# Stacked score rows with the part index innermost

**Trace summary.** One profiled execution on the slowest core, in us unless ns is written; L12 is line 12 of the kernel. 1 busy time (PEld: TensorE's weight loads), 2 busy tenths in 40 slices (PEclk: granted clock), 3 DMA queues, 4 the chain that ended last, 5 costly groups with the idle time before them and its releaser, 6 DMA issues. The chain is left out here.

```text
span 4240.8 us, 108288 instructions
## 1 busy us (share of the span) xinstructions
PE 3592.7 (85%) x32452; PEld 2892.1 (68%) x32453; DVE 2573.8 (61%) x5724; ACT 1710.2 (40%) x3522; POOL 1468.6 (35%) x2973
## 2 busy tenths in 40 slices
PE   5998993699899984888886599899999996579999
PEld 4666662589799973666664466667666674579998
DVE  4776767744344434776774467677676774964444
ACT  3554551133333332444453245454454543013333
POOL 2333337065233325555541333333332332501110
PEclk8999995599999996999998799999999998569999
DMA  8998984345222237999995789989999995433332
GB/s 120 147 146 131 145 126 149 119 97 114 71 75 76 75 88 138 169 166 163 171 153 96 87 115 116 117 109 119 107 117 115 113 117 85 143 97 93 95 93 85
DMA packets 719529, 493.82 MB, mean 116 GB/s; under 512 B 85082, under 2 KB 706522, under 8 KB 719338
## 3 DMA queue, kind: packets, MB, share of 16 engines
q1 hardware_dynamic: 683161, 438.57, 64.3%
q0 software_dynamic: 36176, 52.66, 5.0%
HBM read 192.79 MB, written 93.46 MB: 68 GB/s over the span
## 5 line engine op out<-in xcount | busy, mean ns | idle before, releaser
L539 ACT ACTIVATE mha_probs<-mha_ST 128x512 f32<-128x512 f32 x512 | 304.1, 594 | 384.4 <-PE mha_ST L414 382.1
L539 ACT ACTIVATE xattn_probs<-xattn_ST 128x512 f32<-128x512 f32 x512 | 303.9, 594 | 292.1 <-PE xattn_ST L414 291.4
L1567 DVE TENSOR_TENSOR experts_xT_lo<-experts_PX,experts_xT_hi 128x256 fp32r<-128x256 f32 x264 | 112.1, 424 | 481.8 <-ACT experts_xT_hi L1549 481.8
L1544 ACT ACTIVATE experts_hid<-experts_PH 128x512 f32<-128x512 f32 x264 | 157.9, 598 | 559.1 <-PE experts_PH L1504 559.1
L695 DVE TENSOR_REDUCE xattn_nmax<-xattn_S 128x4 f32<-128x512 f32 x512 | 346.4, 680 | 31.5 <-PE xattn_S L402 30.8
L695 DVE TENSOR_REDUCE mha_nmax<-mha_S 128x4 f32<-128x512 f32 x512 | 339.9, 681 | 31.8 <-PE mha_S L402 31.3
L1528 PE MATMUL experts_PY<-experts_wd_hi,experts_hT_hi 128*128 x1056 | 318.9, 302 | 0.1
L1528 PE MATMUL experts_PY<-experts_wd_lo,experts_hT_hi 128*128 x1056 | 297.5, 282 | 0.0
L1528 PE MATMUL experts_PY<-experts_wd_hi,experts_hT_lo 128*128 x1056 | 296.9, 281 | 0.0
L402 PE MATMUL mha_S<-mha_ks,mha_qs 96*128 96x128 bf16 x2048 | 214.5, 230 | 59.3 <-DMA mha_ks<-mha_k_parts 55.9
L414 PE MATMUL xattn_ST<-xattn_qs,xattn_ks 99*128 99x128 bf16 x2048 | 207.9, 225 | 63.3 <-DMA xattn_qs<-xattn_mT 63.3
(11 more groups left out here) (299 smaller groups left out, 10599.7 us busy)
## 6 DMA issues: line engine op xcount, KB each, us to landing
xattn_qs<-xattn_q_parts SPq DMA_DIRECT2D x384, 128.0 KB, 5.0
xattn_ks<-xattn_k_parts SPq DMA_DIRECT2D x384, 128.0 KB, 4.8
mha_qs<-mha_q_parts SPq DMA_DIRECT2D x384, 128.0 KB, 5.1
mha_ks<-mha_k_parts SPq DMA_DIRECT2D x384, 128.0 KB, 5.4
expert_rows_scratch<-experts_y_out SPq DMA_DIRECT2D x136, 128.0 KB, 1.9
xattn_ctx_in<-in_ctx SPq DMA_DIRECT2D x32, 512.0 KB, 5.6
x_scratch<-xattn_y_out SPq DMA_DIRECT2D x128, 128.0 KB, 4.9
route_x_in<-x_scratch SPq DMA_DIRECT2D x32, 512.0 KB, 4.5
```

Of the source, the lines that this page charges most:

```text
L539: act.activation(probs[:, i % 2, HB * j:HB * j + HB, :].rearrange("p h q -> p (h q)"), ST[j % 2][:, :], ACT.Exp, scale=float(HD) ** -0.5). ...
L1544: act.activation(hid[:, i % 2, :], PH[i % 2][:, :], ACT.Gelu).then_inc(gelu_done, 1)
L1567: dve.tensor_tensor(xT_lo[:, k, :, :].rearrange("p c t -> p (c t)"), PX[k][:, 0:D], xT_hi[:, k, :, :].rearrange("p c t -> p (c t)"), ALU.s ...
```

**Timings so far.**

| what | value |
|---|---|
| time, median of 3 runs | 4245.18 us (4237.62 to 4249.18) |
| span of the profiled execution | 4240.8 us |
| PE busy | 3592.7 us (85%) |
| PEld / DVE busy | 2892.1 us (68%) / 2573.8 us (61%) |
| ACT / POOL busy | 1710.2 us (40%) / 1468.6 us (35%) |
| SyncE's and ACT's DMA queue (q1) | 683161 packets, 438.57 MB, 64.3% of 16 engines |
| stacking copies | 1536 of 128 KB |
| first and last scores of the phases | 52.9 to 2282.0 us (two xattn phases), 2384.9 to 3556.0 us (mha) |

**Task.**

```python
q = (query @ Wq.T + bq).reshape(B, -1, 16, 16)      # 16 heads of 16
k = (key @ Wk.T + bk).reshape(B, -1, 16, 16)
v = (value @ Wv.T + bv).reshape(B, -1, 16, 16)
scores = jnp.einsum('bqhd,bkhd->bhqk', q, k) / np.sqrt(16)
probs = jax.nn.softmax(scores, axis=-1)
out = jnp.einsum('bhqk,bkhd->bqhd', probs, v).reshape(B, -1, 256)
return out @ Wo.T + bo
```

**Patch.** The row of a stacked element was 16 * s + d (s the combination, d the head dimension) and becomes 6 * d + s, for queries and keys alike. The source, the number of copies, their sizes and their order stay.

```diff
                         for s, part in enumerate(slots):
-                            sp.dma_start(tile[16 * s:16 * s + 16, m % 2, :, cols], parts[r][:, m % 2, :, part, cols]).then_inc(stacked[m % 2][half], 16)
+                            sp.dma_start(tile[s:ROWS:len(slots), m % 2, :, cols], parts[r][:, m % 2, :, part, cols]).then_inc(stacked[m % 2][half], 16)
```

**Estimate beforehand.** The prediction took TensorE to set the pace in the attention phases, with 146.4 us of transfer waits reachable; 60% of the remaining 130 us, 78 us, off 4245 gave 4167 us. It predicted 4168 us, range 4100 to 4238 us.

**After the run.** New time over old: 0.9629, so faster.

The changed kernel takes 4080.67 us, median of 4 runs (4076.02 to 4083.08), against 4241.4 us for the kernel before, median of 4 (4215.02 to 4249.18); the ratio is 0.9629 with a 95% interval of 0.9605 to 0.9653.

A forecast was written before the change was run, and what follows sets the result against it.

The forecast's parts named there:

- The write side: Stacking copies: sixteen engines writing sixteen neighbouring rows plausibly makes them slow; spread rows were expected to let copies through faster.
- the comparison behind it: A 128 KB stacking copy takes 5.4 us to land, a store of the same 128 KB to HBM 1.9 us.
- The rival: Stacking copies are slow for their 512-byte pieces or their reads: no change at all; within 0.3% given 0.18.
- The share of waits that goes: Score products' transfer waits in the attention phases: some 60% of the remaining 130 us goes, 78 us.
- one wait of 16.6 us: Among the 55.9 us of stacked-parts waits: too long for a queue of copies, so let stay.
- Nothing else on the path moves: Attention phases: beyond the 78 us of waits, no other change on the path; 4245 - 78 gives 4167 us.
- The maxima's waits: Score products' waits for negative maxima, 63.3 and 12.6 us: read as time behind stacking copies on the same queue.

**Why the prediction had the cause right and the size wrong.**

**The main cause.** In this kernel, copies that write sixteen neighbouring partitions get about 110 GB/s together, 1.2 us for a 128 KB copy that is issued every 0.66 us, so they queue up and TensorE waits for them. With rows six apart the copies run at 195 to 198 GB/s, the rate of issue, and land after 2.6 instead of 5.4 us (`mha_ks`); the score products' waits for transfers fell from 146.4 to 20.7 us, and the kernel from 4241.4 to 4080.67 us. With rows two apart instead, copies landed after 2.8 to 2.9 us and the kernel took 4097.22 us. With neighbouring rows kept and copies cut to a quarter of the columns, which leaves most stacked columns stale, 136.5 of the 158.8 us that the attention phases gained were gained as well, and with such short copies the row order made no difference mid-phase (TensorE busy 912.36 us with neighbouring rows and 913.00 us with rows six apart, in 950 us each). So it is the time that the copies take, not the order of rows in the products. The Trainium skill (SBUF — State Buffer, in the section on the DMA port swizzle) puts 16 neighbouring partitions on 4 of 16 ports and gives 104 GB/s as measured for them; the 109 to 113 GB/s here agree. That ports are what the rows share was not tested apart from how far they lie from each other.

**The write side was the right guess, but the comparison behind it did not show it.** The prediction set the 5.4 us of a stacking copy against 1.9 us for a store of the same size to HBM. That store runs in the experts' phase, with no stacking copies ahead of it; a store of 128 KB to HBM inside the attention phases took 4.9 us before and 2.0 us after. So 5.4 against 1.9 us measured the queue, which the DMA shares about 1 showed as well, and that the cause lay in the writes was a guess that came true. What shows it is the change: pieces of 512 bytes, their number and the reads stayed, and the packets' time fell from 64.3% to 41.0%. The rival, that the copies are slow for their pieces or their reads, is out.

**The share of waits that goes was too small.** Of 146.4 us the prediction left one wait of 16.6 us alone and took 60% of the rest, 78 us. Measured: 125.7 us went (146.4 to 20.7). The longest wait shrank too, 16.6 to 11.6 us. Of the 88 waits 83 were under 4 us, so copies that land 2.2 to 2.8 us sooner end most of them. An estimate wait by wait would have come closer: with 2.2 to 2.8 us taken off each, 40 to 29 us are left.

**Part of that was given back.** TensorE's idle time in the attention phases, from the first score product of each to the last, fell by 91.9 us only. Of the 125.7 us, 9.5 us lay ahead of these first products; inside the phases waits for transfers fell by 116.2 us (125.3 to 9.1), and idle time of every other kind grew by 24.3 us on balance. The transposition of the maxima's parts, which now waits for GpSimd, alone grew by 30.1 us (21.3 to 49.7 us in two phases, 9.8 to 11.5 us in the third). That 91.9 us lies near the 78 us of the prediction is luck: a share that was too small and a wait that was in no term nearly cancel.

**"Nothing else on the path moves" was the step that failed.** The prediction put the change of TensorE's busy time at nothing, without a reason. It fell by 66.9 us in the attention phases with the same products, 49.3 us of it in the last phase, where the granted clock went from 0.93 to 0.98. The 91.9 us of idle time, the 66.9 us of busy time and 8.0 us outside the phases make up the 166.8 us between the two spans (4240.8 and 4074.0 us); without the busy time the span would have been 4140.9 us, inside the predicted range of 4100 to 4238 us.

The clock's part has two sources. In the last phase before, 13 of the 15 waits for the keys' parts came with a fall to 1.2 GHz; after a wait of 1.93 us it stayed there for about 6 us. With the waits for transfers gone or shorter the falls at them went from 15 to 1, and the time lost to them from 46.2 to 2.5 us. In every kernel measured whose waits for transfers went, with rows two apart, with short copies and with both short copies and rows six apart, only the fall at the first wait of that phase was left. The second source is not a wait: a group of sixteen products of two columns each comes 16 times in the phase, and the clock fell behind 11 of them before and behind 6 after, 29.0 against 11.9 us lost. Why 6 is open. With the short copies it fell behind 15 (neighbouring rows) and 14 (rows six apart) of the 16, so neither the waits nor the row order alone sets this number. It is hardly an accident of the one execution that was traced: 17.1 us are 0.004 of the span's clock, and the four executions of the kernel after lie at 0.908 to 0.910.

So less waiting goes with less busy time only as far as the falls at waits reach. With 401.7 us of waits for transfers (the maxima's copy issued by ScalarE, see below) TensorE's busy time in the phases was 2226.6 us, with 146.4 us 2132.2, with 25.9 us (rows two apart) 2076.8 and with 20.7 us 2065.3. But with short copies it was 2082.4 us at 39.2 us of waits and 2084.5 us at 10.9 us.

**The maxima's waits hang on the stacking copies, but not on the shared queue alone.** The prediction read them as time behind the stacking copies, since both are issued on one queue. They did go with the copies' time, 75.9 to 1.9 us. But issued by ScalarE on a queue of its own, with the rows as before, the small copy made TensorE wait 336.6 us, and the kernel took 4580.5 us. In both kernels it is issued at once when the maxima are ready, so it is held up after its issue. In that kernel SyncE no longer stops until the maxima are ready, and its stacking copies bunch: eighteen issued in 15.4 us. That SyncE's order had protected the small copy would explain the loss; it was not tested apart from the queue.

**What to carry to other kernels.**

When many copies within SBUF write few partitions each, compare the rate in a stretch of copies with the rate of issue: if the DMA engines are full and the rate stays under that, choose a layout that spreads one copy's rows, as long as every reader can take the same permutation. Compare copies with others that stand in the same queue, not with one from a quiet phase. Where TensorE's waits go, count what the clock gives back beside them, from stretches at both levels, and look for falls that have another cause and stay. Before a small urgent transfer is moved to another queue, ask what will then no longer hold back the bulk: here the move made the kernel 8.4% slower.

**What the runs showed of the hardware that was not expected.**

- Neighbouring and spread rows differ this much with the same 512-byte pieces: 113 against 195 GB/s in stretches of copies, and, over all of the queue's packets, a mean packet time of 64 against 39 ns (16 engines x 4240.8 us x 64.3% / 683161 packets, and 16 x 4074.0 us x 41.0% / 683161).
- A 1.93 us wait of TensorE was followed by about 6 us at half clock: from 2900 to 2908 us the clock was 0.65, 0.50, 0.50 and 0.64, which is 3.4 us lost, more than the wait itself.
- Sixteen products of two columns each, 1.95 us in which TensorE counts as busy, were followed by a fall to 1.2 GHz as well, 11 times out of 16 in the kernel before.
- A 12 KB copy on ScalarE's queue, which held nothing else (3.15 MB in all, 256 such copies), made TensorE wait up to 7.6 us while SyncE's copies filled the engines.
